# Causal attention on eight cores of Trainium2: the mask added to the scores by VectorE in PSUM instead of by a matmul of TensorE

## The chip, the cores and the metric

The kernel runs as one program on the 8 cores of one Trainium2 chip (trn2). The metric is the device time of one execution in microseconds (us), taken from the slowest core.

## The reference, cut to what matters

One transformer block with adaptive layer norm: attention over 1024 tokens of 1024 features for each of 4 batches, then a small feed-forward step with gated low-rank experts. The change lies in the attention, in the line that masks the scores.

```python
h = _layernorm(x) * (1 + ca) + sa
q, k, v = (split_heads(h @ W.T) for W in (Wq, Wk, Wv))      # 16 heads of 64
scores = jnp.einsum('bhqd,bhkd->bhqk', q, k)
scores = jnp.where(causal, scores, -jnp.inf)
attn = jax.nn.softmax(scores / jnp.sqrt(jnp.float32(D)), axis=-1)
ctx = jnp.einsum('bhqk,bhkd->bhqd', attn, v)
x = x + ga * (ctx.transpose(...).reshape(b, s, e) @ Wo.T + bo)
x = x + gb * ffn(_layernorm(x) * (1 + cb) + sb)
```

## The kernel before, in words

Each core owns 4 query tiles of 128 tokens (every second tile of one batch) and computes keys and values for the whole batch. Float32 products are made of float32r halves: an operand is split in a high part ("hi", rounded) and the rest ("lo"), and three matmuls (hi by hi, hi by lo, lo by hi) stand for one product.

**Pairs, slots and units.** `attention_phase` runs 8 pairs of heads, n = 0 to 7. A pair is worked off in 11 slots, j = 0 to 10. A unit u = 0 to 7 is one head of the pair (u // 4) and one query tile (u % 4). Its scores have 256, 512, 768 or 1024 columns (`key_tiles(u)` tiles of 128 keys), so units 0 and 4 are the narrow ones and units 3 and 7 the wide ones. Odd units lie in the PSUM tile psB, even ones in psA.

**TensorE** (`@block.tensor`, loop at L615 to L642) does in slot j, in this order: in slot 0 the first part of a projection for the values (`project`, L504), `scores(n, j)` (L451, L452 and the mask at L454), from slot 2 on `transposes(n, j - 2)` of the softmaxed rows (L469), in slots 1 and 3 four transposes of the values (L518), in slots 4, 6, 8 and 10 `context` (L488, L489) for two units, and then one part of a projection for this pair or the next (L504, 128x512 matmuls). In pairs 2, 4 and 6 slot 0 also holds 16 one-column matmuls (L574). In slot 1 the value transposes follow the scores at once, in slot 3 they follow the softmax transposes. PLAN (L81) gives the slots of the projections: the values of this pair in slots 0 to 2, the queries of the next pair in slots 3 and 4, its keys in slots 5 to 9. The last pair has a plan of its own, and from its slot 5 on it takes up matmuls of the output projection (L595, OUT_PLAN).

**VectorE** (`@block.vector`, L930 to L955) does in slot j: `invert` of unit j - 1 (L795, one column), `row_max` of unit j (L790, the maximum of a row of scores, read from PSUM), `context_sum` (L815), `normalize` of unit j - 1 (L800, in SBUF), `pt_lo` of unit j - 2 (L808), `v_lo` in slots 1 and 3 (L835), `qk_lo` (L826, L829) after a slot that ended a projection, and in slots 0, 2, 4 and 6 `late_sum` (L851: one 128x1024 step of a matrix-vector product whose weights come by DMA). The engine works strictly in this order, so what stands behind `row_max` waits with it for TensorE's scores.

**ScalarE** (L751 to L775) does the exponential (L657, with the negated maximum as bias), `pt_hi` (L669), `v_hi` (L711), `qk_hi` (L703) and the copy of a finished projection out of PSUM to the tile Zs (L692). TensorE's value transposes wait for that copy; its softmax transposes wait for `normalize`; `context` waits for `pt_lo` and, in slot 4, for `v_lo` of slot 3; `scores` of unit u waits for the exponential of unit u - 2.

**GpSimd** (POOL) splits the weights of the next pair: L397 makes W_hi and L402 W_lo, 128x1024 each and always one behind the other, as soon as the projection that used the old weights is finished. In a pair this is the case three times: at the end of slot 2 (values), of slot 4 (queries) and of slot 9 (keys).

**SP** issues the DMAs in a fixed order; the weights of the output projection (Wo_in) wait for the last projection of pair 7 (L354).

**The mask.** `mask16` is a 128x256 bfloat16 tile, 0 or -3.0e38, made once (L863 to L869) from an iota; `ident16` is a bfloat16 identity made by GpSimd (L381, L387). The last 256 columns of every unit's scores get the mask by one more matmul into the open accumulation group, which also closes it:

```python
if diagonal:
    last = pe.matmul(psS[u % 2][:, width - 2 * P:width], ident16[:, :], mask16[:, :],
                     start=False, stop=True)
last.then_inc(scores_done, 1)
```

**A second place that the change touches** is slot 0 (L618 to L623). `covered` is how many of the 24 matmuls of a projection are issued ahead of the scores. For pairs 1 to 6 the slot's part is 0 to 24 and 18 of them come first. For pair 7 the part is 0 to 16 only (FIRST_V), but 18 are issued, and slot 1 issues 16 to 24: matmuls 16 and 17 run twice.

## Time and profile before

| what | us |
|---|---|
| median of 3 runs (lowest to highest) | 599.08 (594.24 to 601.2) |
| the profiled execution's own time | 594.0 |
| its span on the slowest core, core 3 | 592.2 |
| spans of the 8 cores | 581.1 to 592.2 |

All times of trace rows are us from the start of the span of core 3. A row of a timeline has the start, the duration, the engine, the line of the kernel, the operation, the tiles it writes and reads, the shape, the count, and in square brackets how long the engine had sat idle and what ended that. Durations of TensorE's matmuls are modelled and overlap (one starts before the record of the one ahead ends), so the price of a matmul in a dense stream is read from start to start.

### The profile page before, as it was taken

The numbers are of one execution on the slowest core, as the hardware profiler recorded it, in microseconds if no ns is written. First come the engines' busy times: TensorE is split into PE (matmuls) and PEld (weight loads), VectorE is DVE, ScalarE is ACT, GpSimd is POOL, SyncE is SP. The second block draws the span as 40 slices with busy tenths as digits, with TensorE's granted clock in tenths as the row PEclk, the third lists the DMA queues.
The fourth block names the chain that finished last, engine by engine and source line by source line (L and its number), as shares of the span: only waits on it lengthen the run. The fifth ranks groups of instructions, "written<-read, shape, count | busy, mean of one in ns | idle before, by whom it ended". The sixth has DMA issues, their size and how long they took to land. (4 is left out here: it accounts for less than half of the span.)

```text
span 592.2 us, 7436 instructions; the slowest of 8 cores (581.1 to 592.2 us)
## 1 busy us (share of the span) xinstructions
PE 517.9 (87%) x2723; PEld 431.4 (73%) x2723; DVE 422.9 (71%) x762; ACT 243.5 (41%) x460; POOL 169.5 (29%) x84
## 2 busy tenths in 40 slices
PE   0367796999999999999999999999966969699996
PEld 0256674887888788888888787888755846499995
DVE  4999856866865885885776776585378169968864
ACT  1245352553553553463454445445276144132220
POOL 1343455212402412322222222200059154200220
PEclk9968897999999999999999999999977998799998
DMA  7957116242242242141241241212099060010001
GB/s 238 329 184 228 50 35 187 77 130 72 72 142 72 72 142 72 72 142 50 89 124 59 64 120 67 71 38 70 5 263 353 3 223 10 35 35 2 37 37 71
DMA packets 15141, 61.35 MB, mean 104 GB/s; under 512 B 2176, under 2 KB 2560, under 8 KB 13056
## 3 DMA queue, kind: packets, MB, share of 16 engines
q1 hardware_dynamic: 15104, 60.87, 32.3%
q8 instruction: 22, 0.36, 0.2%
q14 instruction: 15, 0.12, 0.1%
HBM read 54.57 MB, written 2.10 MB: 96 GB/s over the span
## 5 line engine op out<-in xcount | busy, mean ns | idle before, releaser
L504 PE MATMUL psX<-hT_hi,W_hi 128*128 128x512 f32 x280 | 114.8, 410 | 0.7 <-ACT Zs L692 0.7
L504 PE MATMUL psX<-hT_lo,W_hi 128*128 128x512 f32 x281 | 110.8, 394 | 0.0
L504 PE MATMUL psX<-hT_hi,W_lo 128*128 128x512 f32 x281 | 110.8, 394 | 0.0
L397 POOL TENSOR_TENSOR W_hi<-W_in,ones 128x1024 fp32r<-128x1024 f32 x22 | 42.0, 1909 | 218.8 <-PE psX L504 205.2
L669 ACT ACTIVATE PT_hi<-psT 128x512 fp32r<-128x512 f32 (+1 forms) x96 | 47.2, 526 | 65.7 <-PE psT L469 65.3
L469 PE MATMUL psT<-identf,Pb 128*128 128x128 f32 x320 | 51.2, 288 | 15.6 <-DVE Pb L800 11.0
L402 POOL TENSOR_TENSOR W_lo<-W_in,W_hi 128x1024 fp32r<-128x1024 f32 x24 | 57.4, 2395 | 21.5 <-ACT W_hi L727 19.8
L808 DVE TENSOR_TENSOR PT_lo<-psT,PT_hi 128x512 fp32r<-128x512 f32 (+1 forms) x96 | 54.2, 592 | 10.9 <-ACT PT_hi L669 10.9
L504 PEld LDWEIGHTS psX<-hT_hi,W_lo 128*128 128x128 f32 x281 | 53.1, 189 | 11.3
L504 PEld LDWEIGHTS psX<-hT_hi,W_hi 128*128 128x128 f32 x280 | 53.2, 190 | 9.9 <-ACT Zs L692 1.1
L504 PEld LDWEIGHTS psX<-hT_lo,W_hi 128*128 128x128 f32 x281 | 53.4, 190 | 9.0
L469 PEld LDWEIGHTS psT<-identf,Pb 128*128 128x128 f32 x320 | 37.1, 146 | 25.9 <-DVE Pb L800 18.5
L790 DVE TENSOR_REDUCE negmax<-psB 128x1 f32<-128x512 f32 (+1 forms) x32 | 30.5, 954 | 35.4 <-PE psB L454 35.3
L800 DVE TENSOR_SCALAR Pb<-Pb,rinv 128x256 f32<-128x256 f32 (+1 forms) x64 | 54.4, 850 | 0.3
L488 PE MATMUL psPV<-PT_hi,Vs 128*128 128x256 f32 x192 | 49.2, 291 | 1.8 <-DVE Vs L835 1.8
L489 PE MATMUL psPV<-PT_lo,Vs 128*128 128x256 f32 x192 | 46.8, 289 | 0.0
L692 ACT ACTIVATE Zs<-psX 128x512 f32<-128x512 f32 x35 | 21.0, 599 | 62.1 <-PE psX L504 62.1
L488 PEld LDWEIGHTS psPV<-PT_hi,Vs 128*128 128x128 f32 x192 | 38.4, 200 | 4.9 <-issue 3.5
L851 DVE SCALAR_TENSOR_TENSOR mod_acc<-late_w,c_silu,mod_acc 128x1024 f32<-128x1024 f32 x28 | 40.2, 1436 | 2.0 <-DMA late_w<-in_wlate 1.9
L790 DVE TENSOR_REDUCE negmax<-psA 128x1 f32<-128x256 f32 (+1 forms) x32 | 21.7, 680 | 24.3 <-PE psA L454 24.2
L657 ACT ACTIVATE Pb<-psA,negmax 128x256 f32<-128x256 f32 (+1 forms) x32 | 22.2, 692 | 41.1 <-DVE negmax L790 41.0
L489 PEld LDWEIGHTS psPV<-PT_lo,Vs 128*128 128x128 f32 x192 | 38.6, 201 | 0.0
(256 smaller groups left out, 1064.4 us busy)
## 6 DMA issues: line engine op xcount, KB each, us to landing
late_w<-in_wlate SPq DMA_DIRECT2D x32, 512.0 KB, 4.9
W_in<-in_wqkv SPq DMA_DIRECT2D x24, 512.0 KB, 5.5
early_w<-in_wearly SPq DMA_DIRECT2D x8, 1024.0 KB, 8.2
Ww_in<-in_w SPq DMA_DIRECT2D x4, 1160.0 KB, 16.4
xn<-in_x SPq DMA_DIRECT2D x8, 512.0 KB, 10.0
Qx<-Qs SPq DMA_DIRECT2D x16, 256.0 KB, 3.8
Wo_in<-in_wo SPq DMA_DIRECT2D x4, 1024.0 KB, 14.6
xt<-in_x SPq DMA_DIRECT2D x4, 512.0 KB, 11.6
```

Of the source, the lines that this page charges most:

```text
L397: pool.tensor_tensor(out=W[0][:, part, :, :], in0=W_in[:, n % 2, :, :], in1=ones[:, 0:1].rearrange("p (a b) -> p a b", a=1).broadcast_to([ ...
L402: pool.tensor_tensor(out=W[1][:, part, :, :], in0=W_in[:, n % 2, :, :], in1=W[0][:, part, :, :].bitcast(F32), op=ALU.subtract).then_inc(w_ ...
L469: last = pe.transpose(psT[i % 2][:, t * P:(t + 1) * P], Pb[:, u % 2, (k0 + t) * P:(k0 + t + 1) * P], identf[:, :])
L488: pe.matmul(psPV[:, q], v, hi[:, k, q], start=k == 0, stop=False)
L489: last = pe.matmul(psPV[:, q], v, lo[:, k, q], start=False, stop=k == tiles - 1)
L504: last = pe.matmul(out, weight, moving, start=i == 0, stop=i == ZMM - 1)
L657: act.activation(Pb[:, u % 2, 0:width], psS[u % 2][:, 0:width], ACT.Exp, bias=negmax[:, u:u + 1], accum_out=rowsum[:, u:u + 1]).then_inc(e ...
L669: act.activation(hi[:, k0:k0 + nk, q:q + P], psT[i % 2][:, 0:nk * P].rearrange("p (k q) -> p k q", q=P), ACT.Copy).then_inc(pthi_done, 1)
L790: dve.tensor_reduce(negmax[:, u:u + 1], psS[u % 2][:, 0:key_tiles(u) * P], AX.X, ALU.max, negate=True).then_inc(max_done, 1)
L800: dve.tensor_scalar(Pb[:, u % 2, 0:width], Pb[:, u % 2, 0:width], rinv[:, u:u + 1], None, ALU.mult).then_inc(norm_done, 1)
L808: dve.tensor_tensor(lo[:, k0:k0 + nk, q:q + P], psT[i % 2][:, 0:nk * P].rearrange("p (k q) -> p k q", q=P), hi[:, k0:k0 + nk, q:q + P].bit ...
L851: ins = dve.scalar_tensor_tensor(out=acc[:, :], in0=late_w[:, i % 2, :], scalar=c_silu[:, k:k + 1], in1=acc[:, :], op0=ALU.mult, op1=ALU.add)
```

## The change

The mask becomes a float32 tile of its own. VectorE adds it to the last 256 columns of the scores in PSUM, in place, and signals itself (`masked`) before it takes the maximum. TensorE's mask matmul, its wait for the mask, and the bfloat16 identity go. The cover of slot 0 is cut at the end of its part.

```diff
-        ident16, mask16 = sb("ident16", [P, P], BF16), sb("mask16", [P, 2 * P], BF16)
+        mask = sb("mask", [P, 2 * P])
...
-            pool.memset(ident16[:, :], 0.0).then_inc(consts_a, 1)
...
-            pool.affine_select(out=ident16[:, :], in_=ident16[:, :], compare_op=ALU.not_equal, fill=1.0,
-                               base=0, pattern=[[-1, P]], channel_multiplier=1).then_inc(consts_ready, 1)
...
-                    if n == 0:
-                        pe.wait_ge(mask_ready, 2)
...
-                    diagonal = c0 + w == width
                     out, keys = psS[u % 2][:, c0:c0 + w], Ks[par][:, head, c0:c0 + w]
                     pe.matmul(out, Qs[par][:, head, q], keys, start=True, stop=False)
-                    last = pe.matmul(out, Qx[par][:, head, q], keys, start=False, stop=not diagonal)
-                    if diagonal:
-                        last = pe.matmul(psS[u % 2][:, width - 2 * P:width], ident16[:, :], mask16[:, :],
-                                         start=False, stop=True)
+                    last = pe.matmul(out, Qx[par][:, head, q], keys, start=False, stop=True)
                 last.then_inc(scores_done, 1)
...
-                        covered = LATER_COVER if n else FIRST_COVER
+                        covered = min(hi, LATER_COVER) if n else FIRST_COVER
...
             def row_max(n, u):
+                width = key_tiles(u) * P
+                edge = psS[u % 2][:, width - 2 * P:width]
                 dve.wait_ge(scores_done, val(n, UNITS, u + 1))
-                dve.tensor_reduce(negmax[:, u:u + 1], psS[u % 2][:, 0:key_tiles(u) * P], AX.X, ALU.max,
+                dve.tensor_tensor(edge, edge, mask[:, :], ALU.add).then_inc(masked, 1)
+                dve.wait_ge(masked, val(n, UNITS, u + 1))
+                dve.tensor_reduce(negmax[:, u:u + 1], psS[u % 2][:, 0:width], AX.X, ALU.max,
                                   negate=True).then_inc(max_done, 1)
```

The two instructions that build the mask (L867, L868) write float32 instead of bfloat16, and the waits for GpSimd's constants count one less.

## Rows read from the trace of the kernel before

**Rows 1.** The page: busy time, share of the span, instructions of each engine
```profile
PE 517.9 (87%) x2723; PEld 431.4 (73%) x2723; DVE 422.9 (71%) x762; ACT 243.5 (41%) x460; POOL 169.5 (29%) x84
```
**Rows 2.** Windows: length, busy us (instructions) by engine; granted clock, DMA share, GB/s
```profile
120.00:400.00 280.00, 276.41 (x1534) 227.18 (x1533) 199.99 (x315) 131.55 (x270) 72.96 (x34) 1.00 0.28 87
```
**Rows 3.** Timeline of PE, pair 3, slots 3 to 6
```profile
240.61 0.39 PE L452 MATMUL psB<-Ks,Qx 128*128 128x512 f32 x1
240.84 0.28 PE L454 MATMUL psB<-mask,ident 128*128 128x256 bf16 x1
240.96 0.60 PE L469 MATMUL psT<-identf,Pb 128*128 128x128 f32 x4
...
246.37 0.36 PE L488 MATMUL psPV<-PT_hi,Vs 128*128 128x256 f32 x1 [0.25 <-DVE Vs L835]
...
255.24 0.36 PE L488 MATMUL psPV<-PT_hi,Vs 128*128 128x256 f32 x1
```
**Rows 4.** Groups by form, DVE, 100 to 470 us
```profile
L808 DVE TENSOR_TENSOR PT_lo<-psT,PT_hi 128x256 fp32r<-128x256 f32 x32 | 13.3, 415 | 0.0
```
**Rows 5.** Timeline of DVE, the first us: two instructions, the second waiting for the first
```profile
2.59 0.17 DVE L858 TENSOR_SCALAR c_exp<-c_exp 128x8 f32<-128x8 f32 x1 [2.59 <-ACT c_exp L724]
2.80 0.20 DVE L859 RECIPROCAL c_exp<-c_exp 128x8 f32<-128x8 f32 x1
```
**Rows 6.** Timeline of DVE, pair 3, slots 5 and 7
```profile
251.82 0.64 DVE L800 TENSOR_SCALAR Pb<-Pb,rinv 128x256 f32<-128x256 f32 x1
252.38 1.28 DVE L808 TENSOR_TENSOR PT_lo<-psT,PT_hi 128x512 fp32r<-128x512 f32 x2
...
261.19 1.23 DVE L790 TENSOR_REDUCE negmax<-psB 128x1 f32<-128x1024 f32 x1 [2.09 <-PE psB L454]
...
262.66 0.60 DVE L800 TENSOR_SCALAR Pb<-Pb,rinv 128x768 f32<-128x768 f32 x1
```
**Rows 7.** Timeline of DVE, pair 3, slots 2 to 4
```profile
237.16 0.96 DVE L790 TENSOR_REDUCE negmax<-psA 128x1 f32<-128x768 f32 x1 [1.55 <-PE psA L454]
...
238.76 1.28 DVE L851 SCALAR_TENSOR_TENSOR mod_acc<-late_w,c_silu,mod_acc 128x1024 f32<-128x1024 f32 x1
...
241.16 1.23 DVE L790 TENSOR_REDUCE negmax<-psB 128x1 f32<-128x1024 f32 x1 [1.05 <-PE psB L454]
242.31 2.72 DVE L800 TENSOR_SCALAR Pb<-Pb,rinv 128x768 f32<-128x768 f32 x1
...
245.55 0.67 DVE L835 TENSOR_TENSOR Vs<-psPV,Vs 128x512 fp32r<-128x512 f32 x1
```
**Rows 8.** Timeline of PE, pair 3, slot 1
```profile
232.90 0.65 PE L518 MATMUL psPV<-identf,Zs 128*128 128x128 f32 x4
```
**Rows 9.** Timeline of ACT, pair 3, slot 1
```profile
232.25 0.60 ACT L692 ACTIVATE Zs<-psX 128x512 f32<-128x512 f32 x1 [0.35 <-PE psX L504]
```
**Rows 10.** Timeline of POOL: the splits of weights
```profile
29.85 2.23 POOL L397 TENSOR_TENSOR W_hi<-W_in,ones 128x1024 fp32r<-128x1024 f32 x1 [3.25 <-DMA W_in<-in_wqkv]
...
240.24 1.89 POOL L397 TENSOR_TENSOR W_hi<-W_in,ones 128x1024 fp32r<-128x1024 f32 x1 [11.36 <-PE psX L504]
242.21 2.40 POOL L402 TENSOR_TENSOR W_lo<-W_in,W_hi 128x1024 fp32r<-128x1024 f32 x1
250.42 1.89 POOL L397 TENSOR_TENSOR W_hi<-W_in,ones 128x1024 fp32r<-128x1024 f32 x1 [5.81 <-PE psX L504]
```
**Rows 11.** Timeline of DVE, 28 to 31 us
```profile
28.07 2.26 DVE L886 TENSOR_SCALAR xn<-xn,mean,rstd 128x1024 f32<-128x1024 f32 x3
```
**Rows 12.** Timeline of PE, pair 3, slots 8 and 9
```profile
263.32 1.03 PE L469 MATMUL psT<-identf,Pb 128*128 128x128 f32 x6
...
267.34 1.06 PE L469 MATMUL psT<-identf,Pb 128*128 128x128 f32 x8 [0.24 <-DVE PT_lo L808]
```
**Rows 13.** Timeline of DVE, pair 0, slot 0
```profile
93.71 0.75 DVE L849 TENSOR_SCALAR mod_acc<-late_w,c_silu 128x1024 f32<-128x1024 f32 x1 [2.60 <-DMA late_w<-in_wlate]
```
**Rows 14.** Timeline of ACT, pair 7, slot 5
```profile
440.89 2.01 ACT L773 ACTIVATE Wo_hi<-Wo_in 128x1024 fp32r<-128x1024 f32 x2 [2.39 <-DMA Wo_in<-in_wo]
```
**Rows 15.** Timeline of DVE, pair 7, slot 6
```profile
449.98 3.46 DVE L851 SCALAR_TENSOR_TENSOR mod_acc<-late_w,c_silu,mod_acc 128x1024 f32<-128x1024 f32 x1 [1.88 <-DMA late_w<-in_wlate]
```

More of the change, by code:

```diff
@@ L262, in attention_phase @@
         vt_done, vhi_done, vlo_done = sem("vt_done"), sem("vhi_done"), sem("vlo_done")
+        masked = sem("masked")
         scores_done, max_done, exp_done, norm_done, rinv_done = (
@@ L380, in _ @@
             pool.memset(identf[:, :], 0.0).then_inc(consts_a, 1)
-            pool.memset(ident16[:, :], 0.0).then_inc(consts_a, 1)
             pool.memset(ones[:, :], 1.0).then_inc(consts_a, 1)
             pool.iota(mask_i[:, :], pattern=[[1, 2 * P]], base=0, channel_multiplier=-1).then_inc(consts_ready, 1)
-            pool.wait_ge(consts_a, 3)
+            pool.wait_ge(consts_a, 2)
             pool.affine_select(out=identf[:, :], in_=identf[:, :], compare_op=ALU.not_equal, fill=1.0,
-                               base=0, pattern=[[-1, P]], channel_multiplier=1).then_inc(consts_ready, 1)
-            pool.affine_select(out=ident16[:, :], in_=ident16[:, :], compare_op=ALU.not_equal, fill=1.0,
                                base=0, pattern=[[-1, P]], channel_multiplier=1).then_inc(consts_ready, 1)
@@ L596, in output_projection @@
                                   start=k == 0 and product == HI_HI, stop=k == PAIRS - 1 and product == LO_HI)
-            pe.wait_ge(consts_ready, 3)
+            pe.wait_ge(consts_ready, 2)
             warm_up(WARM_UP[0])
@@ L863, in _ @@
             step = chain_of(mask_chain)
-            dve.wait_ge(consts_ready, 3)
+            dve.wait_ge(consts_ready, 2)
             dve.wait_ge(limit_loaded, 16)
             step(dve.tensor_copy(mask_f, mask_i[:, :]))
-            dve.tensor_scalar(mask16[:, 0:P], mask_f[:, 0:P], 0.0, MASKED, ALU.is_gt, ALU.mult).then_inc(mask_ready, 1)
-            dve.tensor_scalar(mask16[:, P:2 * P], mask_f[:, P:2 * P], limit[:, 0:1], MASKED, ALU.is_gt, ALU.mult
+            dve.tensor_scalar(mask[:, 0:P], mask_f[:, 0:P], 0.0, MASKED, ALU.is_gt, ALU.mult).then_inc(mask_ready, 1)
+            dve.tensor_scalar(mask[:, P:2 * P], mask_f[:, P:2 * P], limit[:, 0:1], MASKED, ALU.is_gt, ALU.mult
                               ).then_inc(mask_ready, 1)
```

## The prediction

> **What bounds the kernel now.** The page comes first [rows 1]: TensorE (PE) is busy for 87% of the span, VectorE (DVE) for 71%, and the change takes work from the first and gives it to the second. A share of the whole is an average over stages, so the next view is the windows. In the six middle pairs, 120 to 400 us, PE is busy for 276.4 of 280 us at the full clock (1.00), DVE for 200.0 [rows 2]. That looks like a plain bound by PE. The timelines then show the few places where PE does stand, and these decide, because pairs 1 to 6 repeat them. I follow pair 3 and count by pairs. In slot 4 `context` starts 0.25 us after PE had nothing left, released by DVE's `v_lo` [rows 3]; slots 8 and 9 hang on DVE too, as shown below. Everything else in the pair is a dense stream of matmuls.
>
> **What the change removes.** Start to start, a 512-column score matmul takes 0.23 us (240.61 to 240.84) and the mask 0.12 us (240.84 to 240.96) [rows 3]; the 283 ns of its record overlap the next matmul. So 64 masks are worth 64 x 0.12 = 7.7 us if every one counts. In pair 7 the two doubled matmuls go as well: 2 x 0.23 = 0.46 us.
>
> **What it adds.** 64 additions of 128x256 float32, PSUM and SBUF into PSUM. No row shows DVE writing PSUM. The nearest is `pt_lo` of 128x256, also one input from PSUM and one from SBUF: 415 ns [rows 4]. The smallest addition cannot be cheaper than a small instruction, 0.17 us [rows 5]; above, two 512-column ones take 1.28 us, 0.64 each [rows 6]. I take 0.41, since shape and inputs are the same. The maximum waits for the addition's signal: of two instructions of which the second waits for the first, the second starts 0.04 us after the record of the first ends (2.76 to 2.80) [rows 5]. So each maximum starts 0.45 us later than it could. Where the maximum was waiting for the scores, which now end 0.12 us sooner, it starts 0.33 us later.
>
> The Trainium skill speaks to this point, in "VectorE: DVE Perf Modes", section "The DRAIN you can't avoid": the next instruction starts only when the pipe of the one ahead is empty, so a semaphore between the two costs nothing extra. Where nothing waits, this trace has `normalize` start at 242.31, 0.08 us before the record of the maximum ahead ends [rows 7], so the wait does cost 0.12 us here. By the rule the addition would cost 0.33 instead of 0.45; that is rival C.
>
> Now the path of a middle pair, place by place.
>
> *Slots 0 and 1.* PE's value transposes start at 232.90 [rows 8], 0.05 us after ScalarE's copy of the projection ends (232.25 + 0.60), and that copy had waited 0.35 us for PE [rows 9]. The projection now ends 0.12 us sooner (mask of slot 0), but the exponential ahead of the copy ends 0.33 later. These 0.45 eat the 0.35 and a little more: the copy starts between 0.02 and 0.12 us sooner, the second if ScalarE's next instruction overlaps its predecessor a little. I take -0.07 us. The mask of slot 1 lies ahead of a wait and brings nothing.
>
> *Slot 2.* A dense stream: -0.12 us.
>
> *Slots 3 and 4.* Here GpSimd (POOL) comes in. W_hi starts at 240.24, when the projection of slot 2 is done, and W_lo at 242.21 ends at 244.61 [rows 10]. `normalize` of 768 columns starts at 242.31 and takes 2.72 us [rows 7], where it takes 0.60 with POOL idle [rows 6]: it stood until W_lo was done and ended 0.42 us behind it. After it come `pt_lo` and `v_lo` (245.55) [rows 7], then PE's `context` at 246.37 [rows 3]. So this stretch hangs on POOL and not on DVE's own work. A `normalize` that starts 0.33 us later still ends 0.42 behind W_lo, so the addition costs nothing here, and the masks of slots 3 and 4 bring nothing. One thing moves, though: the `late_sum` of slot 2, 238.76 to 240.04 [rows 7], stands behind an addition and now ends at 240.37, and W_hi wants to start at 240.12. What happens to POOL when a DVE instruction is already under way is seen at the start of the kernel: three of them run until 30.33 [rows 11], a W_hi that began at 29.85 lasts 2.23 us, to 32.08 [rows 10], so 1.75 after DVE let go, against 1.89 undisturbed. By this W_hi ends at 240.37 + 1.75 = 242.12 instead of 240.12 + 1.89 = 242.01: +0.11 us for W_lo, `normalize` and `context`. Without such contention it would be 0, with no cover from POOL at all 0.33.
>
> *Slots 5 and 6.* PE's stream is dense (its `context` of slot 6 at 255.24 has no idle time ahead) [rows 3]; both masks count: -0.24 us. On DVE the two additions fall into its idle time, which is 2.09 us ahead of the next maximum [rows 6]; what stands behind them in its queue (`normalize`, `pt_lo`, `late_sum`) is wanted by PE only a slot later.
>
> *Slots 7 to 9.* The maximum of unit 7 starts at 261.19 after waiting for PE, `normalize` of unit 6 runs 262.66 to 263.26 [rows 6], and PE's transposes of it start at 263.32 [rows 12]. PE reached them just then, so there is no slack: the addition comes through as +0.33 us, the mask of slot 7 being in that sum. The 0.24 us stall at 267.34, on `pt_lo` [rows 12], is the same chain (maximum, exponential, `normalize`, `pt_lo`) one unit on and moves along with PE; it isn't paid twice.
>
> A middle pair: -0.07 - 0.12 + 0.11 - 0.24 + 0.33 = +0.01 us; six of them +0.1.
>
> *Pair 0.* In slot 0 DVE waits 2.60 us for a DMA [rows 13], which hides the first addition. Later in its slots 0 to 3 one whole addition stays on the way to `context`, with no mask to set against it: +0.45. Slots 5 to 9 as above: -0.24 + 0.33. Together +0.5.
>
> *Pair 7.* Without a next pair to project, PE stands for DVE's chains in slots 1 to 3: up to four additions come through (0.33 + 3 x 0.45 = 1.7), less 0.46 for the doubled matmuls: +1.2. But ScalarE then waits 2.39 us for the DMA of Wo [rows 14] and DVE 1.88 us for another in slot 6 [rows 15]; both outlast the delay. The Wo transfers start when the last projection is done, which comes 2 x 0.12 + 0.46 = 0.7 us sooner. So the pair gives between -0.7 and +1.2; I take -0.2, nearer to the DMA because these two waits lie last.
>
> Preparing the mask in float32 and dropping GpSimd's identity lie in the first 4 us, before the first input has landed: nothing. No DMA is moved. Sum: 0.1 + 0.5 - 0.2 = +0.4 us. Against the profiled execution's own 594.0 that is 594.4; carried to the median of the runs shown, which is 5.1 us higher, 599.08 + 0.4 = 599.5 us. (What a measurement of this kernel can tell from no change is about 1%, 6 us.)
>
> **The rivals.**
>
> *A, the lost turn (slower).* In slot 5 `normalize` of unit 4 starts at 251.82 [rows 6] while W_hi runs from 250.42 to 252.31 [rows 10]; it waits and gets its turn before W_lo starts (0.08 us after W_hi, as at 242.21). Its margin is 0.49 us, and 0.33 is used up. If the addition costs over 0.61 us instead of 0.45, W_lo goes first and holds `normalize` for 2.40 us more: it ends at about 254.9 instead of 252.46, `pt_lo` (ending at 253.66 now [rows 6]) at 256.1, and PE's `context`, at 255.24 now [rows 3], starts 0.9 late. Seven pairs give 6.3 us, and the longer addition at least 2 x 0.16 x 7 = 2.2 more in slots 2 and 7: 599.5 + 8.5 = 608. For it: no row prices a write to PSUM. Against it: the row with the same inputs.
>
> *B, the saving in full (faster).* DVE has 80 of 280 us free, and if the stalls of slots 4, 8 and 9 came from something else than the rows name, all masks would count: 599.1 - 7.7 - 0.5 = 590.9. Against it: `normalize` ends 0.06 us ahead of the transposes that need it.
>
> *C, the wait for nothing.* With 0.33 instead of 0.45 per addition, slot 7 gives 0.12 less in 7 pairs, `late_sum` overlaps W_hi by only 0.13 and costs nothing (0.11 less in 6 pairs), slots 0 and 1 0.05 less in 6, pair 0 0.12 less: 1.9 us, so 597.6.
>
> That the change doesn't do what it says can be left out: the mask matmul is gone from the code, and its place in PE's stream with it.
>
> **How the numbers follow.** The forecast has 0.58, A 0.22, B 0.10, C 0.10. Forecast and C lie within 1%, so same 0.68, slower 0.22, faster 0.10. The forecast's own range, with pair 7's ends and the spread of the runs, is 597 to 602.5; it reaches to C on one side. For 8 in 10 I go from 594.5, leaving out B, to 608, which takes in most of A.
>
> **What would show it.** Right: PE's rows lose 64 matmuls and about 8 us of busy time while the span hardly moves; additions of 0.41 us and maxima 0.04 behind; the stall of slot 8 grows by 0.3; `normalize` of 768 columns in slot 3 is shorter by what it starts later; W_hi of slot 2 lasts longer than 1.89; `normalize` of unit 4 keeps its 0.3 to 0.6 us. Wrong: additions over 0.61 us, a `normalize` of unit 4 near 3 us (A), or pairs that are 0.9 us shorter (B).

## The result, and the profile after

The changed kernel took 602.62 us in the median of 29 runs, the kernel before 599.01 us in as many of its own, on the same chip. The ratio is 1.010, with a 95% interval of 1.0076 to 1.0125. In some executions, of either kernel, the cores of one die show a lower granted clock and take some per cent longer; medians here are over all executions, ratios over those without this, so the two can differ. The profiled execution of the changed kernel took 603.83 us. The kernel before had 593.1 to 593.9 us in all three later comparisons, and there the changed kernel came to 1.0017 [1.0001, 1.0032] and 1.0025 [1.0012, 1.0038]. So two questions stand: what the 1 to 1.5 us are that the change costs in the later comparisons, and what the other 4.5 us of the first were (1.010 is 6 us).

The page after, busy time of PE and the granted clock in 40 slices, answers to [rows 1].

```profile
PE 521.5 (87%) x2657; PEld 437.7 (73%) x2657; DVE 445.2 (74%) x826; ACT 243.0 (40%) x460; POOL 170.3 (28%) x82
...
PEclk9969997999999999999999999999878867788887
```

The clock line of the kernel before:

```profile
PEclk9968897999999999999999999999977998799998
```

66 instructions are gone from PE (64 masks and the two doubled matmuls), 64 came to DVE. But PE's busy time did not fall by 8 us, it rose by 3.6. The last six slices say why: the granted clock there is 0.7 to 0.8, where it was 0.9 in four of six before. Next, the list of cores (span, mean granted clock):

```profile
core 0: 587.8 us, clock 0.964
...
core 4: 600.8 us, clock 0.923
core 5: 602.0 us, clock 0.922
core 6: 587.4 us, clock 0.961
```

And the windows of core 5 (columns as in [rows 2]):

```profile
120.00:400.00 280.00, 271.52 (x1487) 224.96 (x1486) 217.09 (x365) 131.46 (x271) 73.75 (x34) 1.00 0.30 87
...
520.00:560.00 40.00, 40.00 (x201) 38.25 (x200) 28.53 (x71) 12.04 (x29) 2.37 (x1) 0.81 0.08 27
560.00:602.00 42.00, 36.25 (x189) 35.72 (x188) 22.73 (x70) 4.96 (x13) 4.75 (x2) 0.80 0.10 38
```

The same of core 0, where the mean clock is high:

```profile
520.00:560.00 40.00, 39.80 (x234) 38.77 (x233) 34.47 (x95) 10.19 (x27) 4.77 (x2) 1.00 0.07 27
```

In the attention PE is 4.9 us less busy than in [rows 2] over the same 280 us. In the feed-forward stage, whose code is the same in both kernels, core 5 is granted 0.81, which lies between the two levels of the clock (0.50 is 1.2 GHz, 1.00 is 2.4 GHz), and issues 201 matmuls in 40 us, where core 0 at 1.00 issues 234. Cores 2 to 5 show the 0.81, cores 0, 1, 6 and 7 do not, and end 10 to 15 us before core 5. The feed-forward stage takes 109.8 to 110.4 us in cores 2 to 5 and 101.1 to 101.5 us in the others. So the slowest core of this execution is slow for what happens in its last 110 us, not where the change lies. The execution is typical of its comparison: in every one of the 29 of the changed kernel at least four cores had a mean granted clock below 0.935, and none took less than 601.2 us, while 8 of the 29 of the kernel before took 592.7 to 594.4 us, as in the later comparisons.

Where the change lies, pair 3 of core 5, DVE's timeline answers to [rows 6] and [rows 7]:

```profile
238.41 0.43 DVE L784 TENSOR_TENSOR psA<-psA,mask 128x256 f32<-128x256 f32 x1 [0.86 <-PE psA L447]
238.88 0.96 DVE L786 TENSOR_REDUCE negmax<-psA 128x1 f32<-128x768 f32 x1
...
240.48 1.27 DVE L847 SCALAR_TENSOR_TENSOR mod_acc<-late_w,c_silu,mod_acc 128x1024 f32<-128x1024 f32 x1
...
242.77 1.22 DVE L786 TENSOR_REDUCE negmax<-psB 128x1 f32<-128x1024 f32 x1
243.91 2.48 DVE L796 TENSOR_SCALAR Pb<-Pb,rinv 128x768 f32<-128x768 f32 x1
246.31 0.68 DVE L804 TENSOR_TENSOR PT_lo<-psT,PT_hi 128x512 fp32r<-128x512 f32 x1
246.91 0.68 DVE L831 TENSOR_TENSOR Vs<-psPV,Vs 128x512 fp32r<-128x512 f32 x1
...
253.55 0.34 DVE L796 TENSOR_SCALAR Pb<-Pb,rinv 128x256 f32<-128x256 f32 x1
```

An addition into PSUM takes 0.43 us, its maximum starts 0.04 us behind it (238.84 to 238.88). `late_sum` ends at 241.75. `normalize` of 768 columns is shorter by what it starts later: 2.48 against 2.72 us. And `normalize` of unit 4 keeps its 0.34 us: it did not lose its turn. POOL beside it, which answers to [rows 10]:

```profile
241.50 2.00 POOL L395 TENSOR_TENSOR W_hi<-W_in,ones 128x1024 fp32r<-128x1024 f32 x1 [11.12 <-PE psX L496]
243.59 2.39 POOL L400 TENSOR_TENSOR W_lo<-W_in,W_hi 128x1024 fp32r<-128x1024 f32 x1
251.79 1.90 POOL L395 TENSOR_TENSOR W_hi<-W_in,ones 128x1024 fp32r<-128x1024 f32 x1 [5.82 <-PE psX L496]
```

W_hi takes 2.00 us instead of 1.89, and ends 1.75 us after `late_sum`, the price that the prediction read from the first 30 us of the kernel. The Trainium skill, "SBUF — State Buffer", section "🔬 SBUF: two separate sides", has the rule behind this: of a VectorE and a GpSimd instruction that want the shared ports, the one that starts first keeps them for its whole length. The trace agrees: `normalize` stood until W_lo's end at 245.98 and ended 0.41 us later. PE's timeline, which answers to [rows 3], [rows 8] and [rows 12]:

```profile
234.28 0.66 PE L510 MATMUL psPV<-identf,Zs 128*128 128x128 f32 x4 [0.23 <-ACT Zs L684]
...
245.83 0.28 PE L447 MATMUL psA<-Ks,Qx 128*128 128x256 f32 x1
246.45 1.03 PE L461 MATMUL psT<-identf,Pb 128*128 128x128 f32 x6 [0.34 <-DVE Pb L796]
247.74 0.36 PE L480 MATMUL psPV<-PT_hi,Vs 128*128 128x256 f32 x1 [0.25 <-DVE Vs L831]
...
264.80 1.03 PE L461 MATMUL psT<-identf,Pb 128*128 128x128 f32 x6 [0.34 <-DVE Pb L796]
```

The new stall of slot 8 is there, 0.34 us. From the value transposes of pair 1 to those of pair 3 it was 93.60 us before (139.30 to 232.90), and it is 93.53 us now (140.75 to 234.28): -0.03 us a pair. Place by place, in pair 3 of core 0 against pair 3 of core 3 of the kernel before: slot 2 gives -0.13 us, slots 3 and 4 +0.12, slots 5 and 6 -0.23, slots 7 to 9 +0.35, slots 0 and 1 -0.13.

From the value transposes of pair 1 to those of pair 7 the median core takes 284.8 us where it took 285.5. Of these 0.7 us, 0.46 are the doubled matmuls, which stand ahead of the value transposes of pair 7.

So the middle pairs are nearly as they were. What is left are pairs 0 and 7, and the clock.

### The profile page after: what moved, and what is told of

The parts are those of the page before. It is cut to its first block and busy times, and to the rows that moved or that the text cites. A ratio compares the mean times of both kernels' runs of the same rounds, so it can differ in the third digit from the quotient of the medians.

```text
span 602.0 us, 7365 instructions; the slowest of 8 cores (587.4 to 602.0 us)
## 1 busy us (share of the span) xinstructions
PE 521.5 (87%) x2657; PEld 437.7 (73%) x2657; DVE 445.2 (74%) x826; ACT 243.0 (40%) x460; POOL 170.3 (28%) x82
## 5 line engine op out<-in xcount | busy, mean ns | idle before, releaser
L661 ACT ACTIVATE PT_hi<-psT 128x512 fp32r<-128x512 f32 (+1 forms) x96 | 47.2, 526 | 54.7 <-PE psT L461 54.3
L400 POOL TENSOR_TENSOR W_lo<-W_in,W_hi 128x1024 fp32r<-128x1024 f32 x24 | 57.8, 2411 | 23.6 <-ACT W_hi L719 21.9
L796 DVE TENSOR_SCALAR Pb<-Pb,rinv 128x256 f32<-128x256 f32 (+1 forms) x64 | 50.6, 791 | 0.3
L481 PE MATMUL psPV<-PT_lo,Vs 128*128 128x256 f32 x192 | 46.1, 287 | 0.0
L649 ACT ACTIVATE Pb<-psB,negmax 128x512 f32<-128x512 f32 (+1 forms) x32 | 29.0, 905 | 29.2 <-DVE negmax L786 29.2
L811 DVE TENSOR_TENSOR ctxT<-psPV,ctx_lo 64x256 f32<-64x256 f32 x32 | 13.2, 411 | 27.3 <-ACT ctx_lo L670 27.0
```

The costliest lines, as they stand in the source:

```text
L400: pool.tensor_tensor(out=W[1][:, part, :, :], in0=W_in[:, n % 2, :, :], in1=W[0][:, part, :, :].bitcast(F32), op=ALU.subtract).then_inc(w_ ...
L481: last = pe.matmul(psPV[:, q], v, lo[:, k, q], start=False, stop=k == tiles - 1)
L649: act.activation(Pb[:, u % 2, 0:width], psS[u % 2][:, 0:width], ACT.Exp, bias=negmax[:, u:u + 1], accum_out=rowsum[:, u:u + 1]).then_inc(e ...
L661: act.activation(hi[:, k0:k0 + nk, q:q + P], psT[i % 2][:, 0:nk * P].rearrange("p (k q) -> p k q", q=P), ACT.Copy).then_inc(pthi_done, 1)
L796: dve.tensor_scalar(Pb[:, u % 2, 0:width], Pb[:, u % 2, 0:width], rinv[:, u:u + 1], None, ALU.mult).then_inc(norm_done, 1)
```

## The experiments

Most of the kernels use two small functions in place of the test `diagonal`, so that each unit (n, u) can be masked by either engine, or by both or none:

```diff
+                if on_vector(n, u):
+                    dve.tensor_tensor(edge, edge, mask[:, :], ALU.add).then_inc(masked, 1)
+                    dve.wait_ge(masked, adds_before(n, u))
...
-                    diagonal = c0 + w == width
+                    diagonal = c0 + w == width and on_tensor(n, u)
```

Twelve runs were made, in three groups on two chips; two of them are the changed kernel again, without an edit. The record does not say on which chip the first comparison ran. Each run is compared with runs of the kernel before on the same chip in the same group. "Period" is the two-pair time from the value transposes of pair 1 to those of pair 3, 93.60 us in the kernel before.

### First group: which part of the change?

The theory after the first comparison was that the additions of pair 7 bring a longer stall there (4.26 us ahead of the transposes of unit 6, where it was 1.5 to 3.0 by core) and, through it, the low clock of the last stage. The rival was the cut of the cover in slot 0.

**cover_only.** The kernel before, with the cover cut and nothing else.

```diff
-                        covered = LATER_COVER if n else FIRST_COVER
+                        covered = min(hi, LATER_COVER) if n else FIRST_COVER
```

> The kernel before with the shorter cover of slot 0 in pair 7 alone (two doubled matmuls go), masks still by TensorE. Theory 1 (the additions of pair 7 lie bare on DVE's chain, and the last stage then runs at a granted clock of 0.81 in more cores and runs): no change, -0.5 us, ratio 0.997 to 1.002. Rival 1 (the shorter cover brings the scores of pair 7 too early and shifts its stalls): most of the change's 6 us, ratio 1.005 to 1.010.

Measured: 593.97 us, ratio 0.9997 [0.9978, 1.0016]. The cover does nothing that can be told.

**cover_old.** All additions by DVE, the old cover.

```diff
+    return True          # on_vector
+    return False         # on_tensor
```

> The changed kernel with the old cover of slot 0 (18 matmuls, two doubled in pair 7), additions by DVE everywhere. Theory 1: as the changed kernel, ratio 1.008 to 1.013. Rival 1: as the kernel before, ratio 0.998 to 1.003.

Measured: 595.08 us, ratio 1.0024 [1.0009, 1.0038]. That is the rival's range (0.998 to 1.003), and the theory's (1.008 to 1.013) is missed. With or without the cover, the additions cost about 0.2% here.

**late_on_pe.** Additions in pairs 0 to 6, the mask matmul in pair 7.

```diff
+    return n < PAIRS - 1                 # on_vector
+    return not on_vector(n, u)           # on_tensor
```

> Additions by DVE in pairs 0 to 6, the mask matmul in pair 7. Theory 1: the cost of pair 7 goes and with it the stall of 4.3 us at its transposes of unit 6 (2 to 3 us instead): ratio 0.998 to 1.004. Rival 2 (the cost comes from all additions, through a clock that falls with VectorE's work, whatever pair they are in): ratio 1.006 to 1.012, because 56 of 64 additions stay.

Measured: 595.01 us, ratio 1.0024 [1.001, 1.0039]. The 4.3 us stall was gone, and the ratio was that of cover_old, with all additions: it lies in theory 1's range and below rival 2's.

**late_on_dve.** The other way round.

```diff
+    return n == PAIRS - 1                # on_vector
+    return not on_vector(n, u)           # on_tensor
```

> The mask matmul in pairs 0 to 6, additions by DVE in pair 7 only. Theory 1: nearly the whole cost with 8 of 64 additions, ratio 1.005 to 1.012, the stall of 4.3 us in pair 7 as in the changed kernel, and at least 4 cores with a mean granted clock under 0.94. Rival 2: an eighth of the cost, ratio 0.999 to 1.002.

Measured: 593.6 us, ratio 0.9998 [0.9984, 1.0012]. The 4.3 us stall was in every core of the profiled execution, and no core's mean clock fell below 0.945 in any of the 12. So the stall alone does not bring the low clock, and theory 1 fell. The ratio lies in rival 2's range, but late_on_pe lay outside it. What the two had in common fell: there were no 6 us to explain in this comparison.

### Second group: the change again, and what a mask is worth

**after_again.** The changed kernel as it is; no edit.

> The changed kernel as it is, beside the kernel before, to see whether the first ratio of 1.010 belongs to the kernel or to the conditions of that comparison. Theory 2 (the change costs 1 to 2 us of work on DVE's path in pairs 0 and 7, and what lies above that is cores whose granted clock drops to 0.81 in the last stage, which the kernel before also meets in some comparisons): ratio 1.001 to 1.005 if no core goes to 0.81, with cores between 588 and 595 us. Rival 3 (the shorter cover and the additions together cost 6 us in any case): ratio 1.008 to 1.013.

Measured: 594.9 us, ratio 1.0017 [1.0001, 1.0032]; cores 587.9 to 592.6 us, clocks 0.950 to 0.964.

**no_mask.** Neither engine masks: the causal mask is left out altogether. The cover is the shorter one.

```diff
+    return False                         # on_vector
+    return False                         # on_tensor
```

> Neither engine masks (this run leaves out the causal mask), with the shorter cover: what the 64 mask matmuls are worth by themselves. Path theory of the prediction: 0.12 us each only in slots 0, 2, 5, 6 and 7, so 0.6 us a pair, 4 to 5 us in all (ratio 0.991 to 0.994); if besides the normalize of slot 3 now starts ahead of W_lo, the stall of 0.25 us idle at the context of slot 4 goes too, up to 8 us (ratio 0.986). Rival 4 (every mask counts): 7.7 us, the same in every slot, with the stall of slot 4 as before.

Measured: 590.93 us, ratio 0.9909 [0.9879, 0.9939]; period 92.40. A pair gives 0.60 us for its 8 masks, not 8 x 0.12 = 0.96: those of slots 1, 3 and 4 lie ahead of waits and bring nothing, as the prediction had it (five by 0.12). The trace has it slot by slot: PE's stream in pair 3 is 0.12 us earlier for each of slots 2, 5, 6, 7 and 0, and the 0.12 that slot 3 gives is lost again at the `context` of slot 4. The ratio is just below its range of 0.991 to 0.994, which the interval meets.

**zero_add.** PE masks every unit and DVE adds a tile of zeros to every unit.

```diff
+    return True                          # on_vector
+    return True                          # on_tensor
...
+            dve.tensor_scalar(mask[:, 0:P], mask_f[:, 0:P], 0.0, 0.0, ALU.is_gt, ALU.mult)
+            dve.tensor_scalar(mask[:, P:2 * P], mask_f[:, P:2 * P], limit[:, 0:1], 0.0, ALU.is_gt, ALU.mult)
```

> TensorE masks everything as before, and VectorE also adds a tile of zeros to the same 256 columns of every unit, with the wait: the price of the addition by itself. Path theory: 0.45 in slot 7, 0.11 through W_hi of slot 2, up to 0.1 in slots 0 and 1, so 0.6 us a pair, with pairs 0 and 7 some 4 to 6 us (ratio 1.006 to 1.010). Rival 5 (additions are hidden by VectorE's idle time): ratio under 1.002. Rival 6 (all 64 lie bare): 64 x 0.45 = 29 us, ratio 1.048.

Measured: 602.23 us in only 6 runs, ratio 1.0142 [1.0079, 1.0204], with three runs at 598.0 to 598.8; the profiled one has cores of 593.2 to 596.5 us. The ratio lies above the range of 1.006 to 1.010, and the interval reaches into it. The period is surer: 94.80, so eight additions cost a pair +0.60 us, for 0.6 expected. They come at two places: 0.13 us at the `context` of slot 4 and 0.46 us at the transposes of slot 8, one whole addition with its wait. No_mask and zero_add together say that in a middle pair the additions take back what the masks give.

**norm_first.** PE masks all units but 5 and 6 of pairs 0 to 6, which DVE does; and in pairs 1 to 6 the inverse and `normalize` of unit 2 stand at the end of slot 2, ahead of `late_sum`. The cover is the shorter one.

```diff
+    return n < PAIRS - 1 and u in (5, 6)     # on_vector
+    return not on_vector(n, u)               # on_tensor
...
+                    middle = 0 < n < PAIRS - 1
-                    if 1 <= j < UNITS + 1:
+                    if 1 <= j < UNITS + 1 and not (middle and j == 3):
...
+                    if middle and j == 2:
+                        invert(n, 2)
+                        normalize(n, 2)
                     if j in LATE_SLOTS:
                         late_sum(n, j)
```

> A version meant to beat both: additions by DVE only in slots 5 and 6 (units 5 and 6, pairs 0 to 6), the mask matmul elsewhere, the shorter cover, and in pairs 1 to 6 invert and normalize of unit 2 at the end of slot 2 ahead of late_sum, so before GpSimd's W_hi and W_lo can hold them. Path theory: the stall before the context of slot 4 goes (0.41 us start to start) and two masks a pair count (0.24): 6 x 0.65 + 0.24, ratio 0.991 to 0.995. Rival 7 (the stall has another cause than W_lo holding normalize): only the masks, ratio 0.997 to 0.999.

Measured: 586.4 us, ratio 0.9879 [0.9847, 0.9911]; period 91.40, so -1.10 us a pair where -0.65 was expected. It beats both kernels, and by more than its theory.

### Third group: why it gained more, and what becomes of the additions then

**order_masks_pe.** The kernel before, old cover, all masks by PE, with the move alone.

```diff
-                    if 1 <= j < UNITS + 1:
+                    if 1 <= j < UNITS + 1 and not (middle and j == 3):
...
+                    if middle and j == 2:
+                        invert(n, 2)
+                        normalize(n, 2)
                     if j in LATE_SLOTS:
```

> The kernel before with all its mask matmuls and no addition; one thing moved: in pairs 1 to 6 the inverse and the normalize of unit 2 (768 columns) stand at the end of slot 2, ahead of late_sum, instead of in slot 3 behind the maximum of unit 3. Theory (the stretch of slots 3 and 4 loses 0.87 us a pair to a normalize held by GpSimd's W_lo, of which only 0.25 us shows as idle time of PE): a two-pair period of 93.60 - 2 x 0.87 = 91.86 us, and 594 - 5.2 = 589 us, a ratio near 0.991. Rival (only the visible 0.25 us of idle goes, and the rest of what the kernel with both edits gained came from its two moved masks): a period of 93.1 us and a ratio of 0.997.

Measured: 588.59 us, ratio 0.9918 [0.9896, 0.994]; period 91.87 against 91.86 expected. The timeline of PE in slot 4 of pair 3 (core 0):

```profile
242.70 0.28 PE L454 MATMUL psA<-mask,ident 128*128 128x256 bf16 x1
242.82 0.82 PE L469 MATMUL psT<-identf,Pb 128*128 128x128 f32 x6
243.40 0.36 PE L488 MATMUL psPV<-PT_hi,Vs 128*128 128x256 f32 x1
```

That of DVE in slots 2 and 3:

```profile
237.26 0.62 DVE L800 TENSOR_SCALAR Pb<-Pb,rinv 128x768 f32<-128x768 f32 x1
237.80 1.28 DVE L851 SCALAR_TENSOR_TENSOR mod_acc<-late_w,c_silu,mod_acc 128x1024 f32<-128x1024 f32 x1
239.06 1.22 DVE L790 TENSOR_REDUCE negmax<-psB 128x1 f32<-128x1024 f32 x1
```

And that of POOL:

```profile
238.13 2.70 POOL L397 TENSOR_TENSOR W_hi<-W_in,ones 128x1024 fp32r<-128x1024 f32 x1 [11.35 <-PE psX L504]
```

The same place in the kernel before, in slot 4 of pair 3:

```profile
244.81 0.28 PE L454 MATMUL psA<-mask,ident 128*128 128x256 bf16 x1
245.08 1.03 PE L469 MATMUL psT<-identf,Pb 128*128 128x128 f32 x6
246.37 0.36 PE L488 MATMUL psPV<-PT_hi,Vs 128*128 128x256 f32 x1 [0.25 <-DVE Vs L835]
```

Six transposes take 0.58 us here (242.82 to 243.40). In the kernel before they took 1.29 (245.08 to `context` at 246.37), with 0.25 shown as idle time: the rest stood between the six, inside one grouped row of 1.03 us. With 0.15 ahead of the group (244.81 + 0.12 to 245.08) the stretch lost 0.87 us a pair. `normalize` takes 0.62 instead of 2.72 us, W_hi takes the wait instead of it (2.70), and nobody wants W_hi that early. The 0.47 us by which norm_first's period is shorter still are its two moved masks, 2 pairs x 2 x 0.12.

**order_adds_dve.** The changed kernel with the same move.

```diff
+                    if middle and j == 2:
+                        invert(n, 2)
+                        normalize(n, 2)
                     if j in LATE_SLOTS:
```

> The changed kernel (all additions by VectorE, no mask matmul) with the same move of the inverse and the normalize of unit 2 in pairs 1 to 6. Theory (the additions cost time only where VectorE's chain ends last, slots 0 and 1 and slots 7 to 9): -0.07 - 0.12 - 0.87 - 0.24 - 0.24 + 0.33 = -1.21 us a pair, a two-pair period of 91.2 us; pairs 0 and 7 as in the changed kernel, so about 594 - 7.3 + 1 = 588 us, a ratio near 0.990. Rival (with the normalize free of GpSimd, the additions of slots 2 to 4 come back onto VectorE's chain at 0.33 us or more a slot): a period of 91.9 us or more and a ratio of 0.994 or more.

Measured: 606.51 us, ratio 1.0227 [1.0203, 1.025]; period 97.2 us in the median core and 95.6 in the one shown. Both missed: the theory's 588 us by 18 us, the rival's bound of 0.994 by 17. The timeline of DVE in slots 2 and 3 of pair 3 (core 1):

```profile
245.99 0.62 DVE L796 TENSOR_SCALAR Pb<-Pb,rinv 128x768 f32<-128x768 f32 x1
246.52 2.92 DVE L847 SCALAR_TENSOR_TENSOR mod_acc<-late_w,c_silu,mod_acc 128x1024 f32<-128x1024 f32 x1
249.37 0.42 DVE L784 TENSOR_TENSOR psB<-psB,mask 128x256 f32<-128x256 f32 x1
249.82 1.22 DVE L786 TENSOR_REDUCE negmax<-psB 128x1 f32<-128x1024 f32 x1
```

That of POOL:

```profile
246.40 1.96 POOL L395 TENSOR_TENSOR W_hi<-W_in,ones 128x1024 fp32r<-128x1024 f32 x1 [11.14 <-PE psX L496]
248.44 3.25 POOL L400 TENSOR_TENSOR W_lo<-W_in,W_hi 128x1024 fp32r<-128x1024 f32 x1
```

And that of PE in slot 4:

```profile
251.69 0.44 PE L461 MATMUL psT<-identf,Pb 128*128 128x128 f32 x2 [0.25 <-DVE PT_lo L804]
253.64 0.36 PE L480 MATMUL psPV<-PT_hi,Vs 128*128 128x256 f32 x1 [1.51 <-DVE Vs L831]
```

This is rival A's mechanism, the lost turn, at a place where nobody had put it. In order_masks_pe `late_sum` starts 0.33 us before W_hi (237.80, 238.13). Here the addition of unit 2 has made everything behind it later, and the masks that are gone have made PE's projection, which releases W_hi, earlier. W_hi now starts 0.12 us before `late_sum` (246.40, 246.52), and gets the next turn. `late_sum` lasts 2.92 instead of 1.28 us, the maximum of unit 3 comes that much later, and `context` of slot 4 stands for 1.51 us. So 0.45 us between the two engines cost a pair 1.86 us (46.83 to 48.69 in pair 3, against order_masks_pe). The turn was lost in all 48 middle pairs of the eight cores, and in none of the 48 of order_masks_pe.

That is not the whole loss. In 21 of the 48 pairs the granted clock falls to 0.50 for some 3 us right behind the stall of `context`, and these pairs are 1.6 us longer than the others (in pair 3, 50.3 against 48.7). In pair 3 of core 0, where the stall of 1.50 us ends at 248.65 (columns as in [rows 2]):

```profile
249.30:252.30 3.00, 3.00 (x11) 2.52 (x11) 2.92 (x6) 0.56 (x2) 0.00 (x0) 0.50 0.50 191
253.00:260.00 7.00, 7.00 (x43) 6.09 (x42) 5.23 (x9) 4.25 (x9) 4.30 (x2) 1.00 0.01 2
```

In the middle pairs of the kernel before, the changed kernel, zero_add and order_masks_pe the clock never leaves 1.00.

**first_on_pe.** The changed kernel, with mask matmuls in pair 0.

```diff
+    return n > 0                         # on_vector
+    return not on_vector(n, u)           # on_tensor
```

> The changed kernel, but pair 0 keeps its mask matmuls and has no addition. Theory (the additions lengthen pair 0 by some 2.3 us in a typical core, in the chain of slots 0 to 3, while the slowest cores of the kernel before are already held by DMAs there): from the value transposes of pair 0 to those of pair 1 about 45.5 us in the median core, as in the kernel before, against 47.9 in the changed kernel; the time of the slowest core moves little, a ratio of 0.999 to 1.001 to the kernel before. Rival (pair 0 is longer because the weights and late_w arrive later, whoever masks): the median stays at 47 to 48 us.

Measured: 594.57 us, ratio 1.0024 [0.9998, 1.0049]. Pair 0 takes 45.4 us in the median core (45.6 in the kernel before). The theory holds for the pair, and its rival fell: without the additions pair 0 is not longer. For the slowest core the ratio lies just above its bounds, and the interval reaches into them.

**after_third.** The changed kernel once more, no edit; this group ran on the other of the two chips.

> The changed kernel once more, on whatever chip this job gets. Theory 2 (the ratio of 1.010 of the first comparison was about 1.002 for the change itself, plus four cores at a granted clock of 0.81 in the feed-forward stage, which the change doesn't bring about by itself): a ratio of 1.001 to 1.005 wherever the last 120 us of cores 2 to 5 are granted as much clock as in the kernel before, and up to 1.010 only with cores at 0.81 in that stage. Rival (the change brings the low clock about): 1.008 to 1.013, with at least four cores whose mean granted clock is under 0.945 in every execution.

Measured: 594.93 us, ratio 1.0025 [1.0012, 1.0038]; no core's mean clock below 0.948 in any of the 12 executions, which took 593.6 to 596.0 us.

### Pairs 0 and 7, over all traces

Medians over the 8 cores of a trace, in us: pair 0 from its value transposes to those of pair 1; pair 7 from its value transposes to the first matmul of the feed-forward stage; and the duration of `normalize` of unit 5 (128x512) in pair 7, over all cores of the traces.

| traces | pair 0 | pair 7 | `normalize` of unit 5 |
|---|---|---|---|
| no addition in pair 0 nor 7: before, cover_only, no_mask, norm_first (units 5 and 6 of pair 0 alone), order_masks_pe | 45.6 to 46.9 | 60.6 to 63.3 | 0.47 to 0.48 |
| additions in pair 0, not in 7: late_on_pe | 47.7 | 61.1 | 0.47 to 0.48 |
| additions in pair 7, not in 0: late_on_dve, first_on_pe | 46.7, 45.4 | 64.9, 65.4 | 2.34 to 2.38 |
| additions in both: the changed kernel (three traces), cover_old, zero_add, order_adds_dve | 47.2 to 48.0 | 64.6 to 65.8 | 2.37 to 2.39 |

The medians part without an exception, though single cores of the two sides overlap. Pair 7 has the lost turn again. There POOL makes eight Wo_lo one behind the other (439.42 to 461.08 in the kernel before), and DVE's SBUF instructions get in between two of them or don't. DVE's timeline, slot 6, in the kernel before:

```profile
447.30 0.47 DVE L800 TENSOR_SCALAR Pb<-Pb,rinv 128x512 f32<-128x512 f32 x1
```

And in the changed one:

```profile
448.02 2.38 DVE L796 TENSOR_SCALAR Pb<-Pb,rinv 128x512 f32<-128x512 f32 x1
450.31 0.41 DVE L804 TENSOR_TENSOR PT_lo<-psT,PT_hi 128x256 fp32r<-128x256 f32 x1
450.65 3.06 DVE L847 SCALAR_TENSOR_TENSOR mod_acc<-late_w,c_silu,mod_acc 128x1024 f32<-128x1024 f32 x1
```

One `normalize` is 1.9 us longer, in all 64 cores of the eight traces with additions in pair 7 and in none of the 48 of the six others. Here in core 5 DVE does not wait for late_w any more, as it did in [rows 15]; it arrives after it.

The lost turn is not all that makes pair 7 longer. In the six traces without additions there, this `normalize` starts 20.2 to 20.4 us into the pair in 23 cores, and 22.5 to 22.8 us into it in the other 25. The pair then takes 59.0 to 62.9 us in the first and 61.5 to 65.2 us in the second. With additions it starts after 22.4 to 22.7 us in all 64 cores, and the pair takes 64.4 to 66.7 us (means 59.9, 63.3 and 65.2 us). So in about half of the cores some 2.3 us are lost ahead of the lost turn, and in the other half nothing. In the kernel before, the second kind are cores 1, 3, 5 and 6, where ScalarE waits 1.9 to 2.8 us for Wo ([rows 14] is core 3); in the other four it does not wait. The granted clock is also at 0.50 for 9.6 to 16.8 us of pair 7 in the kernel before and for 11.1 to 21.9 us in the traces of the changed one. How much each of the three costs was not separated.

DVE's timeline in pair 0, slots 2 and 3, core 0 of the kernel before:

```profile
94.86 0.58 DVE L800 TENSOR_SCALAR Pb<-Pb,rinv 128x512 f32<-128x512 f32 x1
...
95.70 3.05 DVE L851 SCALAR_TENSOR_TENSOR mod_acc<-late_w,c_silu,mod_acc 128x1024 f32<-128x1024 f32 x1
...
98.74 1.20 DVE L790 TENSOR_REDUCE negmax<-psB 128x1 f32<-128x1024 f32 x1
```

The same of after_third:

```profile
96.08 1.98 DVE L796 TENSOR_SCALAR Pb<-Pb,rinv 128x512 f32<-128x512 f32 x1
...
98.31 1.27 DVE L847 SCALAR_TENSOR_TENSOR mod_acc<-late_w,c_silu,mod_acc 128x1024 f32<-128x1024 f32 x1
...
99.58 0.41 DVE L784 TENSOR_TENSOR psB<-psB,mask 128x256 f32<-128x256 f32 x1
100.02 1.22 DVE L786 TENSOR_REDUCE negmax<-psB 128x1 f32<-128x1024 f32 x1
```

In both, W_lo runs from 95.2 or 95.4 us to 97.7. Before, `normalize` went ahead of it and only `late_sum` stood behind it. Now `normalize` stands behind W_lo, and the whole `late_sum` comes after that. Its end moves from 98.75 to 99.58, and with the addition of unit 3 the maximum moves from 98.74 to 100.02, 1.28 us. Without additions in pair 0, `late_sum` stood behind W_lo in all 56 cores of seven traces; with them `normalize` did in 32 of 56. But the pair takes 47.8 us in the mean both of these 32 and of the other 24, against 46.1 without additions, so the lost turn alone does not explain the growth. The two kinds of cores differ in when the weights come, too. The additions of units 1, 2 and 3 all lie on this chain, 3 x 0.45 = 1.35 us if each counts in full. How much of the 1.6 to 2.3 us in the median core (47.2 to 48.0 against 45.6) is lost turns and how much the additions themselves was not separated.

## Why the prediction came out as it did

The forecast was +0.4 us. The first comparison gave a ratio of 1.010 and medians 3.6 us apart (602.62 and 599.01), with a last stage at a low clock; the later ones gave +1.0 us (1.0017) and +1.5 us (1.0025). All three medians lie in the range of 594.5 to 608.

*What bounds the kernel: right.* The middle pairs decide and hang on a few chains through DVE and POOL. No_mask gave 0.60 us for 8 masks, not 0.96. One sign did not come: PE's busy time did not fall by 8 us. The low clock of the last stage added to it in the profiled execution.

*The price of an addition: right.* 0.41 to 0.43 us and 0.04 behind it, for 0.41 and 0.04. Rival C, by which the wait is free, fell: the maximum starts 0.04 us after the addition's end, while `normalize` behind a maximum, which waits for nothing, starts 0.08 before the maximum's end (242.77 + 1.22 to 243.91, in the timeline above). The sum of the two, 0.12 us, is read from two different pairs of instructions; the 0.46 us that zero_add lost in slots 7 and 8 fits 0.45 and not C's 0.33. So the rule of the Trainium skill that was weighed there ("VectorE: DVE Perf Modes", section "The DRAIN you can't avoid") doesn't agree with this trace, which has the wait at 0.12 us.

*Middle pair: right.* +0.01 forecast, -0.03 measured, and so are its parts: +0.12 for +0.11 in slots 3 and 4, -0.23 for -0.24 in slots 5 and 6, +0.35 for +0.33 in slots 7 to 9. Only slots 0 and 1 gave more, -0.13 for -0.07. W_hi is 0.11 us longer, as forecast.

*Slots 3 and 4: right in the sum, mis-sized in what was there to gain.* The prediction read the stall as 0.25 us of idle time. The move showed 0.87. That error did not touch the forecast, because the additions don't change it, but it made norm_first's expectation too small.

*Pair 0: mis-sized.* The step "one whole addition stays on the way to `context`" gave +0.5; the median core of the changed kernel lost 1.6 to 2.3 us, and first_on_pe showed that it is the additions of pair 0 that cost this. Not one but three additions lie on the chain there. `normalize` of unit 1 also falls behind W_lo in 32 of 56 cores, but the pair is as long in the mean of the other 24, so the share of that stays open.

*Pair 7: wrong in its reason and in its sign.* The prediction took -0.2, "nearer to the DMA because these two waits lie last". They were read in core 3, one of the two cores with the longest pair 7, and there they do outlast the delay: 65.0 us before. For a typical core they do not. Half of the cores never waited for Wo, and `normalize` of unit 5 loses its turn to POOL, 1.9 us that no term of the sum had. The pair of the median core grew from 63.3 to 65.2 us, or by +1.4 once the doubled matmuls, which lie ahead of it, are taken off; the bounds were -0.7 to +1.2.

*Why the total was near all the same.* The metric is the slowest core. In the kernel before pair 0 takes 47.4 us in its slowest core and pair 7 takes 65.2; the changed kernel has medians of 47.2 to 47.9 and about 65.2. So the change brings most cores to where the slowest was, and that costs the slowest little: the feed-forward stage starts at 490.9 to 492.2 us in the last core of the three traces of the changed kernel, against 490.3 in the kernel before and 488.6 in cover_only. Part of the match is therefore luck: two terms that were too small met a metric that hides most of them.

*Rival A: wrong place, right mechanism.* `normalize` of unit 4 kept its turn. The same loss came at `normalize` of unit 5 in pair 7, at `normalize` of unit 1 in pair 0 in 32 of 56 cores, and at `late_sum` in order_adds_dve.

*Rival B: fell.* No ratio of the changed kernel lies below 1. The stalls are what the rows named, and even with no mask at all a pair gives 0.60 and not 0.96 us.

*The clock: not foreseen.* In the first comparison cores at 0.81 in the last stage ended 10 to 15 us behind cores at 1.00. Neither pair 7's additions nor its stall (late_on_dve) nor the change as a whole (after_again, after_third) brought it back, on two chips. The kernel before was itself at 599.01 us in the first comparison, 5 us above its later medians, which speaks for a condition of that comparison. Under it the changed kernel was the slower one: none of its 29 executions escaped, and 8 of 29 of the kernel before took what they took later. Why is open, and that the change has no part in it is not shown; the 0.22 for slower by over 1%, at whose edge this comparison lies, had been given for another reason.

The experiments leave a better kernel: norm_first at 0.9879 [0.9847, 0.9911].

## What to carry to other kernels

Where two engines take turns at SBUF, look at the margin by which each instruction gets its turn, not only at what waits now: moving a piece of work costs little in itself, and then a whole foreign instruction where a turn is lost, so check every instruction behind the added one against every one of the other engine's. A stall can also cost more than its length, where the granted clock falls behind it. Before a stall is priced from an idle-time bracket, set the length of the grouped row beside one that runs undisturbed. And where the metric is the slowest of many cores, forecast the slowest core, and say what the change does to the others.

## What the hardware did that was not expected

- TensorE was granted 0.81 for long stretches: in core 5 from 464.5 us on, apart from short drops to 0.50, though it was busy for 40.00 of 40 us from 520 on. In the same stage 384-column matmuls start 0.20 us apart there, and 0.17 to 0.18 us apart in core 0 at 1.00.
- Behind one and the same stall of 1.5 us in order_adds_dve, TensorE was granted 0.50 for some 3 us in 21 of 48 pairs, each 1.6 us longer, and kept 1.00 in the other 27. What tells them apart was not looked into.
- The order of turns was visible to a tenth of a microsecond: 0.33 us ahead won, 0.12 us behind lost 1.64 us (2.92 against 1.28 for the same `late_sum`), in 48 of 48 pairs each.
- GpSimd held by VectorE ended 1.75 us after VectorE let go, in four places: W_hi at 32.08 (VectorE until 30.33), at 243.50 (241.75), at 240.83 in order_masks_pe (`late_sum` until 239.08) and at 248.36 in order_adds_dve (`normalize` until 246.61).
